# Strassen's scheme for the product of x and the composed matrix, in a two-layer mixture-of-LoRA kernel

### Which function is being tuned?

```python
# x: (8, 128, 512) float32, 1024 tokens; E = 8 experts, R = 16
def cond(x, ids, W, Wr, A, B):          # layer 1
    logits = x @ Wr.T + 5.0 * one_hot(ids)      # one id per 128 tokens
    topw, topi = top_k(logits, 2)
    gates = scatter(softmax(topw), topi)        # (tokens, E)
    h = einsum('td,erd->ter', x, A)
    return x @ W.T + 2 * einsum('ter,te,eor->to', h, gates, B)

def ffn(y, W_base, b_base, W_router, A, B):   # layer 2, the same form, no id
    ...
    return y @ W_base.T + b_base + 2 * lora(y)

return x + ffn(cond(x, ...), ...)
```

### Which lines change?

The product of x and the composed 512x512 matrix M is done by Strassen's scheme in Winograd's form, on 2 by 2 blocks of both. x is split into token halves and column halves, M into row halves (chunks 0, 1 and 2, 3) and column halves. For each of two 128-column groups `u` there are seven block products of six 128x512 matmuls each. Four sums of blocks of x (`xs`) and four of blocks of M (`mt`) are formed by VectorE and split in high and low like all else. Four of the products (P1, P5, P6, P7) go to more than one piece: ScalarE copies the running sums out of PSUM (`copy_term`) and VectorE adds them to x in `xt`, which becomes the result. `small_sums` runs for all eight tiles ahead of the block products, through three PSUM banks that ScalarE empties (`take_small`), and the gates of each layer are worked out for all eight tiles at once. The second layer's corrections to the logits go to two PSUM banks in three steps, the third in the bank of the first.

```diff
+BANK_T = (3, 4, 4, 4)
+CORRECTIONS = [(3, 0, 3), (4, 3, 6), (3, 6, 8)]
 ...
# ScalarE
+            hi_s(1)
+            hi_t(1)
+            take_small(0)
+            hi_s(2)
+            hi_t(2)
+            take_small(1)
+            hi_t(3)
+            take_small(2)
+            hi_s(3)
+            hi_t(4)
+            take_small(3)
+            hi_s(4)
+            for i in range(4, NB):
+                take_small(i)
 ...
# VectorE, in gates(layer), layer 1
+                    for n, (bank, a, b) in enumerate(CORRECTIONS):
+                        dve.wait_ge(corr_done, n + 1)
+                        add(second[:, a:b, :], ps[:, bank, 0:(b - a) * SM].rearrange("p (t c) -> p t c", c=SM),
+                            small[:, a:b, SM:2 * SM]).then_inc(corr_added, 1)
 ...
+            def add_term(u, term, h, j):
+                n = 4 * u + TERMS[term]
+                dve.wait_ge(term_out, n + 1)
+                add(result[:, h, j, :], result[:, h, j, :], terms[:, n, :]).then_inc(x_plus, 1)
 ...
+            gates(0)
+            lo_gated(0, 0)
+            lo_gated(0, 1)
             dve.wait_ge(in_b2, 16)
             dve.wait_ge(b2_hi, 1)
             lo(b2_l[:], b2[:], b2_h[:]).then_inc(b2_lo, 1)
+            add_term(0, "P1", 0, 0)
+            add_term(0, "P5", 1, 2)
+            add_term(0, "P6", 0, 2)
+            add_term(0, "P7", 1, 0)
+            add_term(1, "P1", 0, 1)
+            add_term(1, "P5", 1, 3)
+            gates(1)
+            add_term(1, "P6", 0, 3)
+            add_term(1, "P7", 1, 1)
+            lo_gated(1, 0)
+            lo_gated(1, 1)
 ...
# TensorE
+            def block_product(bank, rows, weights, start, stop, a=0, b=HT):
+                for k in range(2):
+                    last = product(ps[:, bank, a:b], [w(k) for w in weights], [x(k)[:, a:b] for x in rows],
+                                   start and k == 0, stop and k == 1, True)
+                return last
 ...
+            for i in range(NB):
+                if i % TILES == 0:
+                    pe.wait_ge(x_lo, 2 * (i // TILES + 1))
+                if i > 2:
+                    pe.wait_ge(small_out, i - 2)
+                small_sums(i)
+            pe.wait_ge(m12_out, 1)
+            pe.wait_ge(b_free, 2)
+            p1(0)
+            p5(0)
+            p6(0)
+            p3(0)
+            p7(0)
+            p2(0)
+            p4(0, BANK_C21[0])
+            p1(1)
+            pe.wait_ge(small_out, NB)
+            p5(1)
             pe.wait_ge(ident_set, 2)
             transposes(0, 0)
+            transposes(0, 1)
+            p6(1)
+            pe.wait_ge(g_lo, 2)
+            corrections(0)
+            corrections(1)
+            pe.wait_ge(corr_added, 1)
+            corrections(2)
+            p3(1)
+            p7(1)
+            for n in range(4):
+                lora1(n)
+            pe.wait_ge(corr_added, 3)
+            p2(1)
+            transposes(1, 0)
+            for n in (4, 5, 6):
+                lora1(n)
+            pe.wait_ge(g_lo, 3)
             transposes(1, 1)
 ...
```

More of the change, by code:

```diff
@@ L32 @@
 SM = ER + E
-CW = 2 * SM + D
 M2W = SM + D
-RB = D // 2
+JW = D // 2
+RB = JW
 RA = M2W - RB
@@ L46 @@
 S1_CASTS += [(n, k, a, b) for n, (k, a, b) in enumerate(S1_LOADS) if k]
-Q = HT // 2
[L50 to L58, removed]
+TERMS = {"P1": 0, "P5": 1, "P6": 2, "P7": 3}
+BANK_B = (5, 6, 0, 1, 7)
+BANK_SMALL = (2, 3, 4)
+BANK_C22, BANK_C12, BANK_C11, BANK_C21 = (5, 1), (6, 2), (7, 3), (0, 4)
+BANK_T = (3, 4, 4, 4)
+CORRECTIONS = [(3, 0, 3), (4, 3, 6), (3, 6, 8)]
+BANK_LAST = 5
+Q = HT // 2
+FINALS = [(0, 0, 0, BANK_C11[0], 0, HT), (0, 0, 2, BANK_C12[0], 0, HT), (0, 1, 0, BANK_C21[0], 0, HT),
+          (0, 1, 2, BANK_C22[0], 0, HT), (1, 0, 3, BANK_C12[1], 0, HT), (1, 0, 1, BANK_C11[1], 0, HT),
+          (1, 1, 3, BANK_C22[1], 0, HT), (1, 1, 1, BANK_C21[1], 0, Q), (1, 1, 1, BANK_LAST, Q, HT)]
 LANG_BIAS = 5.0
@@ L75, in sem @@
             return ctx.enter_context(nc.semaphore(name))
-        s1 = sb("s1", [P, KC, S1W + RA], f32)
-        m2b = sb("m2b", [P, KC, RB], f32)
+        s1_w = sb("s1", [P, KC * (S1W + RA)], f32)
+        s1_wh, s1_wl = sb("s1_h", [P, KC * (S1W + RA)], f32r), sb("s1_l", [P, KC * (S1W + RA)], f32r)
+        s1, s1_h, s1_l = [t[:].rearrange("p (k c) -> p k c", k=KC) for t in (s1_w, s1_wh, s1_wl)]
+        xs, xs_h, xs_l = [t[:, 0:4 * 2 * HT].rearrange("p (s k c) -> p s k c", s=4, k=2) for t in (s1_w, s1_wh, s1_wl)]
+        terms = s1_w[:, 0:8 * HT].rearrange("p (n c) -> p n c", c=HT)
+        m2b_w = sb("m2b", [P, KC * RB], f32)
+        m2b_wh, m2b_wl = sb("m2b_h", [P, KC * RB], f32r), sb("m2b_l", [P, KC * RB], f32r)
+        m2b, m2b_h, m2b_l = [t[:].rearrange("p (k c) -> p k c", k=KC) for t in (m2b_w, m2b_wh, m2b_wl)]
+        mj0 = m2b
+        g1_h, g1_l = [t[:].rearrange("p (h c) -> p h c", h=HALVES) for t in (m2b_wh, m2b_wl)]
+        g2_h, g2_l = sb("g2_h", [P, HALVES, HT], f32r), sb("g2_l", [P, HALVES, HT], f32r)
+        gt_h, gt_l = (g1_h, g2_h), (g1_l, g2_l)
         m1 = sb("m1", [P, KC, SM], f32)
@@ L98, in adaln_ffn @@
         lang = sb("lang", [P, NB, E], f32)
[L99 to L110, removed]
+        small = sb("small", [P, NB, 2 * SM], f32)
+        second = sb("second", [P, NB, SM], f32)
+        logit = sb("logit", [P, NB, E], f32)
+        top = sb("top", [P, NB, E], f32)
+        place = sb("place", [P, NB, E], u32)
+        diff = sb("diff", [P, NB], f32)
+        expd = sb("expd", [P, NB], f32)
+        den = sb("den", [P, NB], f32)
+        pair = sb("pair", [P, NB, 2], f32)
+        hot = sb("hot", [P, NB, 2, E], f32)
+        hotw = sb("hotw", [P, NB, 2, E], f32)
+        gate = sb("gate", [P, NB, E], f32)
+        gated = sb("gated", [P, NB, ER], f32)
         ps = ctx.enter_context(nc.psum_tensor("ps", [P, 8, 512], f32))
-        small = ps[:, BANK_SMALL:BANK_SMALL + TILES, :]
         in_s1 = [sem(f"in_s1_{n}") for n in range(len(S1_LOADS))]
@@ L128, in adaln_ffn @@
         a_hi, a_lo = sem("a_hi"), sem("a_lo")
-        b_hi, b_lo = sem("b_hi"), sem("b_lo")
-        small1_done = sem("small1_done")
-        small2_done = sem("small2_done")
+        m11_out, m21_out, m12_out = sem("m11_out"), sem("m21_out"), sem("m12_out")
+        m22_hi, j1_hi, b_free = sem("m22_hi"), sem("j1_hi"), sem("b_free")
+        s_sum, s_hi, s_lo = sem("s_sum"), sem("s_hi"), sem("s_lo")
+        t_sum, t_hi, t_lo = sem("t_sum"), sem("t_hi"), sem("t_lo")
+        small_done, small_out = sem("small_done"), sem("small_out")
+        corr_done, corr_added = sem("corr_done"), sem("corr_added")
         exp_in, exp_out = sem("exp_in"), sem("exp_out")
         gated_done = sem("gated_done")
[L134 to L138, removed]
+        tr_done = sem("tr_done")
+        g_hi, g_lo = sem("g_hi"), sem("g_lo")
+        term_done, term_out = sem("term_done"), sem("term_out")
+        x_plus = sem("x_plus")
+        z_done, z_out = sem("z_done"), sem("z_out")
         stored = sem("stored")
@@ L156, in _ @@
             sp.dma_start(bias[:], bias_d).then_inc(in_bias, 16)
-            for n, (h, j, _, a, b) in enumerate(Z_PIECES):
+            for n, (_, h, j, _, a, b) in enumerate(FINALS):
                 sp.wait_ge(z_out, n + 1)
-                sp.dma_start(out_d[h, j, :, a:b], result[:, j, h, a:b]).then_inc(stored, 16)
-            sp.wait_ge(stored, 16 * len(Z_PIECES))
+                sp.dma_start(out_d[h, j, :, a:b], result[:, h, j, a:b]).then_inc(stored, 16)
+            sp.wait_ge(stored, 16 * len(FINALS))
         @block.gpsimd
@@ L171, in _, with hi_a, hi_x, hi_s @@
         def _(act):
[L173 to L180, removed]
+            def hi_a(d):
+                act.wait_ge(a_done, d + 1)
+                nc.scalar.copy(cw_h[:, d, SM:], ps[:, d, 0:RA]).then_inc(a_hi, 1)
+            def hi_x(h, c):
+                act.wait_ge(in_x[h], 16)
+                nc.scalar.copy(xt_h[:, h, 2 * c:2 * c + 2, :], xt[:, h, 2 * c:2 * c + 2, :]).then_inc(x_hi, 1)
+            def hi_s(n):
+                act.wait_ge(b_done, NS)
+                act.wait_ge(s_sum, n)
+                nc.scalar.copy(xs_h[:, n - 1], xs[:, n - 1]).then_inc(s_hi, 1)
+            def hi_t(n):
+                act.wait_ge(t_sum, n)
+                nc.scalar.copy(mt_h[:, n - 1], mt[:, n - 1]).then_inc(t_hi, 1)
+            def take_small(i):
+                act.wait_ge(small_done, i + 1)
+                nc.scalar.copy(small[:, i, :], ps[:, BANK_SMALL[i % 3], 0:2 * SM]).then_inc(small_out, 1)
             def exponential(n):
@@ L184, in exponential, with hi_gated, copy_term @@
                 nc.scalar.activation(expd[:], diff[:], ACT.Exp).then_inc(exp_out, 1)
[L186 to L194, removed]
+            def hi_gated(layer, h):
+                n = 2 * layer + h
+                act.wait_ge(tr_done, n + 1)
+                nc.scalar.copy(gt_h[layer][:, h, :], ps[:, BANK_T[n], :]).then_inc(g_hi, 1)
+            def copy_term(u, term, bank):
+                n = 4 * u + TERMS[term]
```

(319 more changed lines are left out.)

42 lines of the change are left out of this document (18 added, 24 removed).

### What does the profiler show before the change?

One profiled execution on the slowest core, in us unless ns is written; L12 is line 12 of the kernel. 1 busy time (PEld: TensorE's weight loads), 2 busy tenths in 40 slices (PEclk: granted clock), 3 DMA queues, 4 the chain that ended last, 5 costly groups with the idle time before them and its releaser, 6 DMA issues.

```text
span 75.2 us, 1117 instructions
## 1 busy us (share of the span) xinstructions
PE 71.5 (95%) x425; PEld 62.9 (84%) x425; DVE 38.7 (52%) x129; ACT 22.0 (29%) x42; POOL 0.8 (1%) x7
## 2 busy tenths in 40 slices
PE   5989999999999999999999999999999999999960
PEld 2269999999999998788898889998888888889950
DVE  0174289599866936801138403008719884374220
ACT  6156574797729601003001011005830102000000
POOL 4000000000000000000000000000000000000000
PEclk9999999999999999999999999999999999999999
DMA  1899999940000000000000000000000370207311
GB/s 11 284 314 375 411 440 407 415 161 0 0 0 0 0 4 0 0 0 9 0 0 0 0 0 0 0 0 0 0 0 9 136 282 37 102 0 279 140 70 70
DMA packets 3172, 7.44 MB, mean 99 GB/s; under 512 B 608, under 2 KB 992, under 8 KB 2912
## 3 DMA queue, kind: packets, MB, share of 16 engines
q1 hardware_dynamic: 3168, 7.38, 25.9%
HBM read 5.28 MB, written 2.10 MB: 98 GB/s over the span
## 4 chain that ended last, share of the span: by engine, by line
PE 91%; DMA 4%; ACT 1%; DVE 1%; issue 0%
PE ps L366 26%; PE ps L364 26%; PE ps L365 26%; PE ps L429 4%; DMA s<-in_s 4%; PE ps L432 4%; PE ps L433 4%; PE ps L405 2%; ACT s_h L198 1%; DVE result L308 1%
## 5 line engine op out<-in xcount | busy, mean ns | idle before, releaser
L364 PE MATMUL ps<-xt_h,cw_h 128*128 128x512 f32 (+1 forms) x36 | 13.6, 378 | 0.0
L366 PE MATMUL ps<-xt_h,cw_l 128*128 128x512 f32 (+1 forms) x36 | 13.3, 369 | 0.0
L365 PE MATMUL ps<-xt_l,cw_h 128*128 128x512 f32 (+1 forms) x36 | 13.3, 368 | 0.0
L364 PE MATMUL ps<-cw_h,xt_h 128*128 128x272 f32 x32 | 9.3, 291 | 0.0
L365 PE MATMUL ps<-cw_l,xt_h 128*128 128x272 f32 x32 | 9.2, 288 | 0.0
L366 PE MATMUL ps<-cw_h,xt_l 128*128 128x272 f32 x32 | 9.2, 287 | 0.0
L366 PEld LDWEIGHTS ps<-xt_h,cw_l 128*128 128x128 f32 x36 | 6.8, 188 | 1.2
L241 DVE TENSOR_TENSOR gt_l<-ps,gt_h 128x512 fp32r<-128x512 f32 x4 | 2.8, 692 | 9.7 <-ACT gt_h L194 9.7
L365 PEld LDWEIGHTS ps<-xt_l,cw_h 128*128 128x128 f32 x36 | 6.8, 188 | 1.0
L364 PEld LDWEIGHTS ps<-xt_h,cw_h 128*128 128x128 f32 x36 | 6.8, 188 | 1.0
L241 DVE TENSOR_TENSOR s_l<-s,s_h 128x256 fp32r<-128x256 f32 (+4 forms) x7 | 5.1, 771 | 3.2 <-ACT s_h L198 3.1
(11 more groups left out here) (73 smaller groups left out, 128.0 us busy)
## 6 DMA issues: line engine op xcount, KB each, us to landing
xt<-in_xt SPq DMA_DIRECT2D x2, 1024.0 KB, 10.2
out<-result SPq DMA_DIRECT2D x7, 256.0 KB, 2.0
s<-in_s SPq DMA_DIRECT2D x2, 516.0 KB, 6.2
m2b<-in_m2b SPq DMA_DIRECT2D x1, 512.0 KB, 7.3
s<-in_s SPq DMA_DIRECT2D x1, 324.0 KB, 4.1
m<-in_m SPq DMA_DIRECT2D x1, 272.0 KB, 7.6
s<-in_s SPq DMA_DIRECT2D x1, 260.0 KB, 2.8
s<-in_s SPq DMA_DIRECT2D x1, 256.0 KB, 3.0
```

Of the source, the lines that this page charges most:

```text
L364: nc.tensor.matmul(out, lhs[0], rhs[0], start=start, stop=False, skip_group_check=again)
L365: nc.tensor.matmul(out, lhs[0], rhs[1], start=False, stop=False, skip_group_check=again)
L366: return nc.tensor.matmul(out, lhs[1], rhs[0], start=False, stop=stop, skip_group_check=again)
```

### What were the times without the change?

| | us | share of the span |
|---|---|---|
| profiled execution, its own time | 76.96 | |
| span of the trace | 75.2 | |
| TensorE matmuls busy | 71.5 | 95% |
| VectorE busy | 38.7 | 52% |
| ScalarE busy | 22.0 | 29% |

### Did it help?

New time over old: 1.031, so slower.

The changed kernel took 80.34 us (median of four runs, 79.19 to 81.27), the kernel before 77.37 us beside it (four runs, 77.03 to 78.79). The ratio is 1.031, with a 95% interval of 1.019 to 1.044; it is taken over the faster executions alone and leaves out 80.7 and 81.27 us after and 78.79 us before, so it is lower than the 1.038 of the two medians. The change made the kernel slower; whether by more than 2% the interval does not settle. The time lies inside the range that was forecast. The profiled execution took 80.7 us, with a span of 78.9.

A forecast was written before the change was run, and what follows sets the result against it. The prediction took TensorE to bound the kernel (91% of the chain its matmuls). Its terms, -2.8 + 1.2 + 0.5 + 3.7 = +2.6 us, were lowered to +2.0 for overlaps, giving 79.6 us, range 77.0 to 81.6.

The forecast's parts named there:

- the largest of three: Third correction, layer 2: TensorE waits for VectorE's split of b2 and six additions ahead of the first's addition; 3.7 us idle.
- the estimate for the narrow matmul: Corrections ahead of the wait: 18 narrow matmuls take about 1.3 us, at half of the 0.13 us at 272 columns.
- 1.2 us in the small sums: Small sums through three banks: tile 4 waits for its low part, tile 6 for ScalarE emptying a bank; about 1.2 us together.
- The splits: Ahead of the high parts of x: sums of 1,024 columns and their splits take VectorE and ScalarE 1.24 and 1.06 us each.
- The saving: Block products: 84 matmuls of 512 columns replace 96; twelve at 0.23 us are 2.8 us off the path.
- the small wait: Corrections wait for both halves of gated rows to be cast and subtracted behind one product; about 0.5 us.
- the sum: Whole kernel: -2.8 + 1.2 + 0.5 + 3.7 = +2.6 us, forecast as +2.0, 79.6 us.
- The deduction of 0.6 us: Whole kernel: some waits overlap losses the kernel has now, so +2.6 us was forecast as +2.0.
- The stated way to the other side: VectorE not behind at the third correction; saving shows less a microsecond, about 75.9 us; faster by over 2% given 0.13.

### Why was the prediction right, and which of its terms were not?

**The main cause: VectorE had a queue ahead of one small addition that TensorE waited for.** The kernel became 3 to 4% slower, 80.34 us against 77.37, because the third correction of the second layer's logits reuses a bank of PSUM and waits until VectorE has added the first; VectorE had the split of b2 and six additions of terms, 4.2 us, ahead of that. The prediction named this wait as the largest of three, and it was. With five of those additions and the split put into an idle time that VectorE had earlier, and the sixth addition put behind, the kernel took 75.05 us. That is 5.3 us less by the medians, and 2.4% faster than the kernel before (ratio 0.968 to 0.983). In the two profiled executions, 2.6 us of the difference is the wait and 2.5 us the lower clock behind it.

**The wait itself was put at 3.7 us and was 2.5.** The prediction let the third correction come 5.1 us after the start of the first and filled 1.3 us of that with 18 narrow matmuls. The corrections ahead of the wait took 0.11 us each, not the 0.07 that came from halving the step of a matmul of 272 columns, so that 18 of them filled 2.0 us. And it was only 4.7 us from the first correction to the third (50.13 to 54.83): six additions in a row took 3.6 us (50.59 to 54.20) and not 4.1, that is 0.60 each, because the mean duration of one (0.68) overlaps the next. The larger error of this term is the estimate for the narrow matmul: 136 columns cost nearly as much as 272 (0.11 against 0.13 us).

**What the prediction lacked: the clock.** It let the wait cost its own length and nothing else. In the trace the granted clock is 1.00 up to the wait, averages 0.75 in it (52.1 to 54.8 us), and is 0.50 (1.2 of 2.4 GHz) from 54.8 to 60.1 us, when TensorE has long been at work again. From the start of the third correction to the first LoRA product TensorE took 6.06 us (54.83 to 60.89); with the wait filled by matmuls of zeros the same instructions took 3.55 us (54.54 to 58.09). So the clock cost 2.5 us, as much as the wait, and the whole kernel with the filled wait took 77.98 us, 2.4 less than without. The Trainium skill says in "TensorE: Matmul & The Clock Gate", section "What's actually happening", that "the default state is throttled, and activity releases the throttle". The filled wait agrees: with TensorE active from 52.1 us on, the clock stayed at 1.00. The narrow matmuls ahead of the wait do not bring the clock down by themselves: with the five additions put earlier, 24 of them ran in a row at 1.00. Whether the same wait behind wide matmuls would bring it down was not tried.

**A wait that was forecast and did not come: 1.2 us in the small sums.** They were to wait for low parts of x (tile 4) and for ScalarE to empty a bank (tile 6). In the trace of the kernel after, the 96 of them run from 22.74 to 34.81 us, 0.126 us apart, the step that they had before. One, in tile 6, is late by 0.05 us:

```profile
31.63 0.28 PE L475 MATMUL ps<-cw_h,xt_l 128*128 128x272 f32 x1
31.75 0.33 PE L473 MATMUL ps<-cw_h,xt_h 128*128 128x272 f32 x1
31.92 0.29 PE L474 MATMUL ps<-cw_l,xt_h 128*128 128x272 f32 x1
```

VectorE had the last low part of x ready at 28.2 us, half a microsecond before tile 4 began at 28.75. The splits took what was forecast (1.22 us for 1,024 columns). The prediction does not write out the times from which it had its 1.2 us, so where that reckoning went wrong stays open.

**The saving and the small wait were right.** Twelve matmuls fewer at 0.23 us are 2.8 us. The wait for the gated rows ahead of the corrections was 0.5 us as forecast (49.39 to 50.13 us, where a step is 0.23). With the queue out of the way the change is worth 1.9 us (75.05 against 76.98). In the profiles, the stretch from the first small sum to the last matmul is 1.8 us shorter (22.31 to 70.32 us, against 22.47 to 72.29 in the kernel before). That is the 2.8 less that 0.5 and less about 0.35 at the second pair of gated rows (63.56 to 64.38 us, where two steps are 0.46), within 0.2 us. The prediction had put this second pair at nothing.

**So the sum was right by errors that cancel, which is luck.** Too much was charged for the wait (1.2 us) and for the small sums (1.2 us), nothing for the clock (2.5 us). The deduction of 0.6 us for losses that the kernel before would have had was a guess; its profile shows no such losses. The stated way to the other side, VectorE not being behind there, with 75.9 us, is what the kernel did with five of the additions put earlier, at 75.05.

### What carries over to other kernels?

When an engine that is not the bottleneck is given more work, look at what stands in its queue ahead of each small result that the bottleneck waits for, and at idle time further up in the same queue that the work could go into; here the order alone was worth 5.3 us by the medians. A wait of TensorE in the middle of a dense kernel can cost its length once more behind it, through the clock, so price both, and look at the clock row under the wait before anything else is blamed. Where the wait can't be taken away, matmuls that change nothing can keep the clock up; here that gave back the clock's half of the loss (77.98 us) and not the wait's (75.05 us with the order changed).

### What did the runs show that was not expected?

The clock does not always fall for the same wait. With the wait of TensorE cut to 1.27 us by putting two of the additions earlier, the same program ran once at a clock of 1.00 and 76.44 us, and three times at mean clocks of 0.956 to 0.978 and 78.96 to 79.39 us. In the profiled one of these the clock was still 1.00 in the wait and averaged 0.55 from 54.0 to 57.7 us, behind it, which cost 1.6 us. With the full wait the loss varies too: one run of the changed kernel had a mean clock of 0.978 and 79.19 us, the other three 0.956 to 0.957 and 79.99 to 81.27 us. A shorter wait is thus not a safe one, and which run is hit was not settled.

A matmul of 136 columns costs 0.11 us in a stream and one of 272 columns 0.13: half the columns save little. Both have to load 128 columns of weights, in 0.19 us a load in the rows of this kernel; whether it is the loads that set this floor was not tried.
